# A routed feed-forward kernel: where the shared expert's work is placed, and how per-sensor weights are fetched

## What was changed

The shared groups are placed 3, 3 and 2: groups 0 to 2 stay in routing bodies 1 to 3, groups 3 to 5 go into the expert loop (one piece every second expert), groups 6 and 7 into the tail, one behind the other. Nothing of the shared expert stands between routing and the expert loop any more. The transposed rows of all groups are kept (`y_all`), and the rounded part and remainder of a group are made just before its units. The conditioning weights come from HBM by an indirect DMA of 128 rows of 33 numbers for each of the 32 token tiles, issued by GpSimd, in place of a one-hot comparison on VectorE and 24 small matmuls per group. The loops over bodies are unrolled.

```diff
 HTOK = GTOK // 2
-EARLY = 5
+EARLY = 3
 NB = NG // 2
-YSLOTS = 6
+LOOPED = 3
 SPG = GTOK // C
 SLOTS = 4
 XS = 8
-LB = 24
-LOOPS = (E - 2 * XS) // LB
+LB = 16
 CW = C + 1
...
-        yhi = sb("yhi", [P, KD, YSLOTS * GTOK], F32R)
-        ylo = sb("ylo", [P, KD, YSLOTS * GTOK], F32R)
+        yhi = sb("yhi", [P, KD, GTOK + 2 * 2 * INTER + 2 * P], F32R)
+        ylo = sb("ylo", [P, KD, GTOK + 2 * 2 * INTER + 2 * P], F32R)
...
-        ytr = sb("ytr", [P, GT, KD, P], F32)
-        front = sb("front", [P, max(2 * GT * D + 2 * GTOK, SLOTS * D + 4 * P + 4 * INTER, 4 * GT * D)], F32)
+        y_all = sb("y_all", [P, NT, KD, P], F32)
...
+        subj_sb = sb("subj_sb", [P, NT], I32)
+        subj_row = sb("subj_row", [P, NT], F32)
+        sensor_i = sb("sensor_i", [P, 1], I32)
+        sensor = sb("sensor", [P, 1], F32)
+        sel_row = sb("sel_row", [P, NT], I32)
+        selw = sb("selw", [P, NT // 2 * CW], F32)
         wblk = sb("wblk", [P, 2, GT, P], F32)
...
         def over_bodies(eng, body):
-            body(0)
-            body(1)
-            with eng.Fori(2, NB) as b:
+            for b in range(NB):
                 body(b)
...
         def piece(j):
-            return j // 3 if j % 3 == 0 else None
+            return j // 2 if j % 2 == 0 else None
         def piece_before(j):
-            return j // 3 if j % 3 == 1 else None
+            return j // 2 if j % 2 == 1 else None
...
-            for g in range(NB - 2, NB):
-                start_sum(g)
+            start_sum(EARLY - 1)
             for slot in range(2):
                 load_w13(SLOTS + slot, slot)
-            start_sum(NB)
             with sp.Fori(1, E // SLOTS - 1) as it:
...
+            def gather_weights(g):
+                if g == 0:
+                    pool.wait_ge(s["sel_row_done"], 1)
+                wait(pool, selw_in[g % 2], g // 2 * GT * 16)
+                wait(pool, s["yrow_done"], (g - NG // 2 + 1) * GT)
+                for i in range(g * GT, (g + 1) * GT):
+                    at = i % (NT // 2) * CW
+                    pool.indirect_dma_start(selw[:, at:at + CW], None, table, bass.IndirectOffsetOnAxis(sel_row[:, i:i + 1], 0),
+                                            bounds_check=NSUB * C - 1, oob_is_err=False).then_inc(selw_in[g % 2], 16)
+            gather_weights(0)
+            gather_weights(1)
             nc.gpsimd.affine_select(out=mark[:, :], in_=mark[:, :], compare_op=ALU.is_equal, fill=0.0,
                                     base=0, pattern=[[-1, P]], channel_multiplier=1)
...
-            for b in range(NB + 1):
-                shared, cond = b > 0, b < NB
+                    last.then_inc(s["ylo_done"], 1)
+            for b in range(NB):
+                shared = b > 0
                 if shared:
                     carry_of(b * 2 - 1)
                     left_of_h(b - 1, 0)
                     left_of_h(b - 1, 1)
-                if shared and cond:
                     scores_of(b - 1)
-                if shared:
                     left_of_h(b - 1, 2)
-                if cond:
-                    left_of_y(b * 2, SLOT[b * 2])
+                left_of_y(b, slot_of(b))
                 if shared:
                     left_of_h(b - 1, 3)
                     left_of_h(b - 1, 4)
                     left_of_h(b - 1, 5)
-                if cond:
-                    carry_of(b * 2)
-                    left_of_y(b * 2 + 1, SLOT[b * 2 + 1])
+                if b + 1 < NB:
+                    gather_weights(b * 2 + 2)
+                    gather_weights(b * 2 + 3)
+                carry_of(b * 2)
+            carry_of(NG - 1)
             scores_of(NB - 1)
-            for u in range(4):
-                left_of_h(NB, u)
...
+            def round_half_y(g, slot, k):
                 act.wait_ge(s["ytr_done"], g * 2 + 2)
-                wait(act, s["unit_done"], (b + par) * UNITS - UNITS)
+                nc.scalar.copy(yhi[:, k, bass.ds(slot * GTOK, GTOK)].rearrange("p (q c) -> p q c", q=GT),
+                               y_all[:, bass.ds(g * GT, GT), k, :]).then_inc(s["yhi_done"], 1)
+            def round_y(g, slot):
+                wait(act, s["unit_done"], g * UNITS - UNITS)
                 for k in range(KD):
-                    last = nc.scalar.copy(yhi[:, k, bass.ds(slot * GTOK, GTOK)].rearrange("p (q c) -> p q c", q=GT), ytr[:, :, k, :])
-                last.then_inc(s["yhi_done"], 1)
+                    round_half_y(g, slot, k)
...
-            for g in (NB - 1, NB):
-                for u in range(UNITS):
-                    silu(g, u)
-                    if g == NB and u >= 4:
-                        act.wait_ge(s["unit_done"], NB * UNITS)
-                        round_w(u - 4, u - 4, 0)
-                    if (g, u) in PAYS:
-                        pay(PAYS[g, u], PAYS[g, u] % 2)
-                    round_h(g, u)
+            for r in range(NG - 3, NG):
+                pay(r, r % 2)
+            act.wait_ge(s["unit_done"], EARLY * UNITS)
+            for e in range(2):
+                round_w(e, e, 0)
...
+            for k in range(KD):
+                act.wait_ge(s["h_done"], E)
+                round_half_y(NG - 1, 1, k)
+            for g in (NG - 2, NG - 1):
+                silu(g, 0)
+                for u in range(1, UNITS):
+                    silu(g, u)
+                    round_h(g, u - 1)
+                round_h(g, UNITS - 1)
...
             def build_blocks(g, par):
-                dve.wait_ge(s["selw_done"], g + 1)
+                dve.wait_ge(selw_in[par], (g // 2 + 1) * GT * 16)
                 wait(dve, s["yrow_done"], (g - 1) * GT)
-                nc.vector.tensor_copy(bias[:, par, :], selw_ps[par][:, :, C]).then_inc(s["bias_done"], 1)
+                weights = selw[:, g * GT % (NT // 2) * CW:][:, 0:GT * CW].rearrange("p (q w) -> p q w", q=GT)
                 nc.vector.tensor_tensor(wblk[:, par, :, :].rearrange("p q (j d) -> p q j d", j=SPT),
-                                        selw_ps[par][:, :, 0:C].unsqueeze(2).to_broadcast([P, GT, SPT, C]),
+                                        weights[:, :, 0:C].unsqueeze(2).to_broadcast([P, GT, SPT, C]),
                                         blocks[:, :, :].unsqueeze(1).to_broadcast([P, GT, SPT, C]),
                                         ALU.mult).then_inc(s["wblk_done"], 1)
-            def select(b):
-                wait(dve, s["selw_done"], b * 2)
-                for par in range(2):
-                    for h in range(2):
-                        last = nc.vector.tensor_tensor(
-                            sel[:, par, h, :].rearrange("p (s c e) -> p s c e", c=C // 2, e=2),
-                            subj32[:, bass.ds(b * (2 * SPG) + par * SPG, SPG), :].unsqueeze(2).to_broadcast([P, SPG, C // 2, 2]),
-                            rowdiff[:, h, :].rearrange("p (c e) -> p c e", e=2).unsqueeze(1).to_broadcast([P, SPG, C // 2, 2]),
-                            ALU.is_equal)
-                    last.then_inc(s["sel_done"], 1)
...
-            g = NB - 1
             choose(NG - 1, 1)
-            gated(g, 0)
             one_hot_pos(NG - 3, 1)
-            gated(g, 1)
             one_hot_exp(NG - 3, 1)
+            sums_of(NB - 1)
             slots_of(NG - 2)
-            gated(g, 2)
             codes_of(NG - 2)
-            gated(g, 3)
             one_hot_pos(NG - 2, 0)
-            gated(g, 4)
             one_hot_exp(NG - 2, 0)
             slots_of(NG - 1)
-            gated(g, 5)
             codes_of(NG - 1)
-            sums_of(NB - 1)
-            g = NB
-            gated(g, 0)
             one_hot_pos(NG - 1, 1)
-            add_shared(g - 1)
             one_hot_exp(NG - 1, 1)
-            for u in range(1, 4):
-                gated(g, u)
+            for e in range(2):
+                for k in range(KD):
+                    left_of_w(e, e, k)
             indices()
             for e in range(XS):
                 read_index(e, e, 0)
             write_index(0, 0)
-            for u in range(4, UNITS):
-                gated(g, u)
-                dve.wait_ge(s["hTlo_done"], g * UNITS + 4)
-                left_of_h(g, u)
-            for e in range(2):
-                for k in range(KD):
-                    left_of_w(e, e, k)
-            add_half(g, 0)
...
                 for j in range(LB):
                     u, v = piece(j), piece_before(j)
                     steady(it * LB + (XS + j), j % XS, it * (LB // XS) + (XS + j) // XS,
                            gate_of=(it + EARLY, u) if u is not None and u < UNITS else None,
                            left_of=(it + EARLY, v) if v is not None and v < UNITS else None,
-                           add_of=(it + EARLY, v - UNITS) if v is not None and v >= UNITS else None)
+                           add_of=(it + EARLY, v - UNITS) if v is not None and v >= UNITS else None,
+                           y_of=(it + (EARLY + 1), 0, j - 2 * UNITS - 1) if 0 <= j - 2 * UNITS - 1 < KD else None)
...
```

(174 more changed lines are left out.)

39 lines of the change are left out of this document (3 added, 36 removed).

## The computation

```python
y = einsum('bct,bcd->bdt', x, w[subj]) + bias[subj][:, :, None]   # 128 samples, 32 rows of 256, 8 subjects
xf = y.reshape(4096, 256)
scores = softmax(xf @ gate_w.T)                       # 64 experts
gate_vals, idx = top_k(scores, 6)
# each expert takes its first 128 tokens (in token order); later ones are dropped
for each expert e: h = silu(xe @ w1[e].T) * (xe @ w3[e].T); ye = h @ w2[e].T    # 176 wide
routed = sum over the 6 of ye * gate_val
z = silu(xf @ sw1.T) * (xf @ sw3.T) @ sw2.T           # the shared expert, 352 wide, all tokens
out = x + routed + z
```

## Where the time went without the edit

| | us |
|---|---|
| median of 3 runs (413.92 to 416.73) | 416.53 |
| profiled execution, its own time | 416.44 |
| its span | 414.7 |
| PE busy (TensorE matmul) | 335.6 (81%) |
| DVE busy (VectorE) | 294.0 (71%) |
| POOL busy (GpSimd) | 240.5 (58%) |
| ACT busy (ScalarE) | 200.9 (48%) |
| L485, indirect DMA that adds to the sums, x64 | 105.8 busy, mean 1,653 ns |
| L476, indirect DMA that gathers rows, x64 | 70.3 busy, mean 1,099 ns |

### Its profile

How to read it: one execution, slowest core, us unless ns; L and a number is a source line. 1 busy time by engine, 2 the same in 40 slices (tenths; PEclk the granted TensorE clock), 3 DMA queues, 4 the chain that set the end, 5 groups by cost and what they waited for, 6 DMA issues and landing times. The chain is left out here.

```text
span 414.7 us, 9201 instructions
## 1 busy us (share of the span) xinstructions
PE 335.6 (81%) x2451; PEld 303.5 (73%) x2451; DVE 294.0 (71%) x887; ACT 200.9 (48%) x472; POOL 240.5 (58%) x221
## 2 busy tenths in 40 slices
PE   1979999999978979787898889988879986995600
PEld 1779899899877978676777778867768875875500
DVE  5495999999999557666776757767667765742634
ACT  1745756656745435454555545555555444432000
POOL 5155355345443267787877877887778877561000
PEclk9969999999999999999999999999998999899665
DMA  7755506505200878998999999999998999758997
GB/s 218 253 183 153 179 1 229 205 22 190 66 0 3 231 224 237 266 240 230 253 242 245 241 220 271 246 237 248 245 250 213 261 236 262 167 65 234 364 385 259
DMA packets 58751, 85.79 MB, mean 207 GB/s; under 512 B 9216, under 2 KB 41312, under 8 KB 58720
## 3 DMA queue, kind: packets, MB, share of 16 engines
q1 hardware_dynamic: 46432, 66.53, 50.0%
q0 software_dynamic: 12288, 18.88, 24.3%
HBM read 58.92 MB, written 26.48 MB: 206 GB/s over the span
## 5 line engine op out<-in xcount | busy, mean ns | idle before, releaser
L485 POOL DMA_INDIRECT acc_dram<-front,wi x64 | 105.8, 1653 | 31.6 <-issue 9.5
L476 POOL DMA_INDIRECT back<-rows_dram,ri x64 | 70.3, 1099 | 21.4 <-issue 11.3
L889 DVE TENSOR_TENSOR ylo<-w,yhi 128x352 fp32r<-128x352 f32 x128 | 66.2, 519 | 4.1 <-ACT yhi L619 3.6
L1245 PE MATMUL bank<-w,front 88*128 88x256 f32 x256 | 67.1, 384 | 0.6 <-DVE front L968 0.6
L1119 PE MATMUL bank<-yhi,sw13hi 128*128 128x256 f32 (+3 forms) x192 | 57.2, 298 | 4.5 <-DVE hf L813 4.5
L1119 PE MATMUL bank<-yhi,sw13lo 128*128 128x256 f32 (+3 forms) x192 | 54.6, 284 | 0.0
L1119 PE MATMUL bank<-ylo,sw13hi 128*128 128x256 f32 (+3 forms) x192 | 54.3, 283 | 0.0
L619 ACT CAST yhi<-w 128x704 fp32r<-128x704 f32 x64 | 50.6, 791 | 0.0
L1227 PE MATMUL bank<-yhi 128*128 128x352 f32 x128 | 49.8, 389 | 0.4
L1245 PEld LDWEIGHTS bank<-w,front 88*128 88x128 f32 x256 | 46.7, 192 | 4.5 <-issue 0.8
L1236 PE MATMUL bank<-ident,front 128*88 128x128 f32 x128 | 26.7, 291 | 28.4 <-DVE front L962 28.3
(11 more groups left out here) (123 smaller groups left out, 810.5 us busy)
## 6 DMA issues: line engine op xcount, KB each, us to landing
w<-w_t SPq DMA_DIRECT2D x64, 352.0 KB
w<-w_t SPq DMA_DIRECT2D x64, 176.0 KB
acc_dram<-zeros SPq DMA_DIRECT2D x11, 512.0 KB, 6.0
x_all<-x SPq DMA_DIRECT2D x8, 512.0 KB, 5.8
rows_dram<-front SPq DMA_DIRECT2D x8, 512.0 KB, 3.1
out<-x_all SPq DMA_DIRECT2D x8, 512.0 KB, 6.9
back<-acc_dram SPq DMA_DIRECT2D x6, 512.0 KB, 6.6
acc_dram<-x_all SPq DMA_DIRECT2D x5, 512.0 KB, 5.8
```

What stands on the lines that cost most here:

```text
L476: pool.indirect_dma_start(xe[:, slot, :], None, rows_dram, bass.IndirectOffsetOnAxis(ri[:, slot, 0:1], 0), bounds_check=N - 1, oob_is_err= ...
L485: pool.indirect_dma_start(acc_dram[a], bass.IndirectOffsetOnAxis(wi[:, slot, 0:1], 0), ey[:, slot, :], None, bounds_check=N + CAP - 1, oob ...
L889: nc.vector.tensor_tensor(w13lo[slot % 2][:, k, :], w13[:, slot, k, :], w13hi[slot % 2].bitcast(F32)[:, k, :], ALU.subtract).then_inc(s["w ...
L1245: last = mm(ey_ps, ehT[0:IH, slot % 2, k, :], w2[:, slot, k, :], start=(k == 0), stop=(k == 1))
```

## Expected

VectorE and TensorE were taken as nearly full in routing bodies, VectorE as bounding the stretch before the loop, transfers as pacing the loop. Sum: 416.5 - 5 - 12 + 5 + 6 = 410.5 us, range 400 to 421.

## Measured

Run time went up by 3.5%.

The changed kernel takes 430.53 us (median of 4 runs, 428.32 to 431.10) against 416.63 us before: a ratio of 1.0346, with a 95% interval of 1.0279 to 1.0414. The ratio leaves out one slower execution of the kernel before (421.80 us), which its median of 4 includes. The forecast was 410.5 us.

A forecast was written before the change was run, and what follows sets the result against it.

The forecast's parts named there:

- the first term: Routing bodies: comparisons and selecting matmuls go, about 2 us a body, 5 us less; gathers, about 9 us, fit GpSimd's idle time.
- The saving that was forecast: Routing bodies: about 2 us a body from dropping comparisons and selecting matmuls, 5 us over the three full ones.
- The price of a gather: Routing bodies: eight indirect DMAs a body at 1.1 us each on GpSimd, about 9 us, fitting its idle time.
- Routing's end to the loop: Between bodies and expert loop: two shared groups' twelve gates, waits, additions and TensorE work go, 12 us less.
- The loop: Expert loop: three shared groups in 48 experts stay under the transfers with little slack, 5 us more.
- The strongest counter-case: Loop bound by TensorE, 3.6 us an expert, 14 us more; tail adds 10: 423 us; slower by over 1%: 0.22.
- The tail: After the loop: a second group adds units and downs, less hidden behind transfers, four late sums follow: 6 us more.
- The three terms of placement: Routing's end to loop 12 us less, expert loop 5 us more, tail 6 us more.
- the body term: Routing bodies: 5 us less over the three full ones, with the gathers fitting into GpSimd's idle time.

## Review

### Why the prediction was wrong

**The cause.** The changed kernel is slower (430.5 against 416.6 us) because VectorE waits in order for conditioning weights that GpSimd gathers too late: 34.8 us of waits in the routing stage, whose last choice of experts is at 137.9 us instead of 117.0. With the one-hot selection put back and all else as changed, the kernel took 407.4 us; with the gathers put into the kernel before, 443.9 us against 417.0; with the same gathers issued up to a body ahead, between GpSimd's other operations, 416.0 us. So of the 23.1 us net that the gathers cost in the changed kernel, 14.5 come from their late place. The runs don't separate VectorE's waits there from TensorE's for the running counts (3.7 us), which stand behind the gathers too.

**The step that failed** is the overlap assumed in the first term. The prediction took 5 us off for the bodies and put the eight indirect DMAs of a body at nothing: "about 9 us, which fits into its idle time". The bodies ended 20.9 us later. GpSimd had the idle time (it was busy for 58% of the span), but not where the gathers stand. They were placed after the last remainder of a body and ahead of the running counts: eight of them, one every 1.31 us, take 10.5 us at the end of a body, just before VectorE's first instruction of the next one asks for their data. The old selection was nearly always done by then: VectorE waited 0.8 us in all for it. At the start the same queue costs 5.6 us, which the prediction left out: weights at 15.3 us instead of 9.7. The saving that was forecast isn't refuted: with gathers for the first two groups only (the others reuse the weights of these), two later bodies start 25.1 and 27.2 us after the one before, against 28.6 and 29.8 before the change, and 28.2 and 29.2 with the placement and the unrolling alone.

**The price of a gather** was taken as GpSimd's time alone. It has a second part: with the gathers moved to where VectorE waits only 0.4 us for them after the first body, the kernel still took 9.1 us more than without the 24 of them (416.0 against 406.9 us). Four groups of VectorE instructions lasted 47.4 us instead of 38.4, and TensorE waited 4.1 us once for a late operation of GpSimd; how the two share the loss is open.

**Routing's end to the loop.** Forecast 12 us less, measured 11.5 less (38.8 to 27.3 us from the last choice to the first up matmul). This is right, and the stretch is 27.3 to 27.6 us in the three other kernels with this placement, though TensorE's granted clock fell to 0.50 to 0.57 there (1.2 GHz most of the time; it had little work) from 1.00.

**The loop.** Forecast 5 us more, measured 4.3 more (214.1 to 218.4 us). What sets the 4.3 us isn't shown: over 200 us of the loop TensorE is busy for 181.4 us, where it was 172.2, and the DMA share is 0.93, where it was 0.94, so transfers no longer pace all of it for certain. The strongest counter-case, a loop bound by TensorE with 14 us more, didn't come.

**The tail.** Forecast 6 us more, measured 0.9 more. The added group makes the stretch from the last down of the loop to the last 36 matmuls 7.8 us longer (15.9 to 23.7), and two things give most of it back. The 36 matmuls took 4.46 us instead of 6.39: TensorE had been busy for 18.5 of the 20 us before them and the granted clock stayed at 1.00, where before it had been busy for 12.3 of 20, the last 6.9 us ahead of them were a wait, and the clock was 0.67 during them. And the rest, from their end to the end of the span, took 17.5 us instead of 22.5. In the chain of waits, the pieces of the engine that issues the last transfers (SyncE) fell from 6.6 to 0.9 us, while the last wait for a transfer is 7.51 us instead of 8.01; why SyncE's pieces were longer before wasn't taken apart.

**The sum.** The three terms of placement are -11.5, +4.3 and +0.9 us, -6.3 in all, against a forecast of -1. Had the body term held, the kernel would have been faster, as it was with the placement alone (-9.6 us, of which 3.5 come before the last choice; VectorE's 16 comparisons there take 7.1 us, where the loop of the kernel before makes 20 in 9.0 us, and what else the unrolling and the smaller preparation of rows give wasn't taken apart). The counter-case of the prediction (a loop bound by TensorE, 423 us) named the wrong stages: the loss was in the one stage that it had counted as a plain saving.

### What to carry to other kernels

A small transfer that replaces arithmetic must be priced at its place in the issuing engine's order: what stands ahead of it, the spacing of the issues (here 8 x 1.31 us), the landing (2.5 us), and which in-order engine asks for it first. Free busy time of the issuing engine over the span says nothing of that. If such gathers are wanted, issue them a stage ahead between other work; here even that only got back to the time before (416.0 against 417.0 us), and the arithmetic that they replaced (about 2 us of VectorE and 1.4 us of TensorE a body) was the cheaper way (407.4 us with it and the new placement).

### What the runs showed of the hardware

GpSimd's work stretches some VectorE instructions by far. In the run with the same gathers issued earlier (416.0 us), a maximum with a constant over 128x256 numbers, 0.30 us in the median of eight, took 3.14 us once. VectorE's timeline there,

```profile
30.04 3.14 DVE L729 TENSOR_SCALAR key<-key 128x256 f32<-128x256 f32 x1
```

and GpSimd's in the same stretch:

```profile
29.52 1.00 POOL L382 DMA_INDIRECT selw<-table,sel_row  x1 [0.31 <-issue]
30.54 2.48 POOL L432 TENSOR_TENSOR ylo<-y_all,yhi 128x512 fp32r<-128x512 f32 x2
32.98 0.48 POOL L411 TENSOR_TENSOR pair<-chosen 128x128 f32<-128x128 bf16 x1
```

The instruction ends at 33.18 us, just after GpSimd's two subtractions. An indirect DMA's issue, two subtractions, and VectorE free again only then: this reads as a block, not a sharing. A second case in the same run is a cast of 128x32 numbers, 0.18 us in the median of eight. It took 1.81 us once, until GpSimd had issued an indirect DMA and done the multiplication behind it. Gathers aren't needed for it: in the kernel before, the same maximum took up to 1.22 us. The Trainium skill ("SBUF — State Buffer", Who interferes with whom) says that VectorE and GpSimd lock a shared pair of ports against each other, that a `tensor_scalar` or a cast can be such a case, and that the loser waits for the whole instruction. This trace agrees in kind, but the wait outlasted one instruction: it held over two that began 0.5 us after VectorE's own. By the same section a reduction never contends on this chip; the one over 128x256 numbers, which reads PSUM, took 416 to 426 ns in all eight groups of this run, in agreement.

The second finding is the clock in the tail: one more group of shared work, directly ahead of the last downs, let the same 36 matmuls run in 4.46 us at a granted clock of 1.00 (2.4 GHz) instead of 6.39 us at 0.67, so the added work was partly paid by the clock. The other runs agree: 4.47 to 4.52 us in the three with the new placement, 6.84 us in the one with the old.
